# Style convolutions and a LoRA feed-forward on eight cores: the setup's transfers, edge chain and order remade

**Trace summary.** How to read it: one execution, slowest core, us unless ns; L and a number is a source line. 1 busy time by engine, 2 the same in 40 slices (tenths; PEclk the granted TensorE clock), 3 DMA queues, 4 the chain that set the end, 5 groups by cost and what they waited for, 6 DMA issues and landing times.

```text
span 112.0 us, 1923 instructions; the slowest of 8 cores (109.3 to 112.0 us)
## 1 busy us (share of the span) xinstructions
PE 105.6 (94%) x691; PEld 100.1 (89%) x691; DVE 84.1 (75%) x197; ACT 57.6 (51%) x107; POOL 10.8 (10%) x36
## 2 busy tenths in 40 slices
PE   4999869999999999999999999999999999999990
PEld 4968557999988999999999999999999999999970
DVE  5389975899999999999999969999959504433041
ACT  5152593899999829984766534745544022000000
POOL 6001520001005000006300000200100000000000
PEclk9999995999999999999999999999999999999999
DMA  3988989999400402800000910000000190003721
GB/s 97 154 217 195 206 244 296 313 307 320 189 3 0 146 0 22 341 12 0 0 6 0 325 50 0 3 6 0 0 0 0 60 315 6 0 0 136 239 116 71
DMA packets 5352, 12.30 MB, mean 110 GB/s; under 512 B 576, under 2 KB 2624, under 8 KB 5344
## 3 DMA queue, kind: packets, MB, share of 16 engines
q1 hardware_dynamic: 5344, 12.19, 35.8%
HBM read 10.09 MB, written 2.10 MB: 109 GB/s over the span
## 4 chain that ended last, share of the span: by engine, by line
PE 71%; DVE 6%; DMA 6%; ACT 6%; SPq 6%; issue 3%; ACTq 0%
PE f2B L1317 15%; PE f1B L1317 15%; PE f0B L1317 12%; PE yB L1288 8%; DMA X<-early 6%; PE qrB L1241 4%; PE qrB L1261 3%; PE tB L1301 3%; PE h0B L1288 2%; ACT WT L565 2%; PE qrB L1253 2%; PE h1B L1288 2%; PE h0B L1207 1%; PE h1B L1207 1%; DVE Y L892 1%
## 5 line engine op out<-in xcount | busy, mean ns | idle before, releaser
L1317 PE MATMUL f2B<-WT,YT 128*128 128x384 f32 x96 | 18.5, 340 | 0.0
L1317 PE MATMUL f1B<-WT,YT 128*128 128x384 f32 x96 | 18.3, 338 | 0.0
L1317 PEld LDWEIGHTS f2B<-WT,YT 128*128 128x128 f32 x96 | 16.5, 188 | 0.0
L1317 PEld LDWEIGHTS f1B<-WT,YT 128*128 128x128 f32 x96 | 16.5, 188 | 0.0
L1317 PE MATMUL f0B<-WT,YT 128*128 128x292 f32 x96 | 14.2, 298 | 0.0
L1317 PEld LDWEIGHTS f0B<-WT,YT 128*128 128x128 f32 x96 | 13.4, 189 | 0.0
L892 DVE SCALAR_TENSOR_TENSOR Y<-yB,d_all,mid 128x510 f32<-128x510 f32 x8 | 6.0, 745 | 5.5 <-ACT mid L546 4.6
L1288 PE MATMUL yB<-G,RR 128*128 128x256 f32 x72 | 9.6, 282 | 0.0
L560 ACT ACTIVATE zT<-tB 96x128 fp32r<-96x128 f32 x4 | 1.1, 269 | 16.4 <-PE tB L1324 16.4
L1288 PEld LDWEIGHTS yB<-G,RR 128*128 128x128 f32 x72 | 9.0, 189 | 0.0
L401 POOL COPY Y<-y_fix 128x2 f32<-128x2 f32 x8 | 3.8, 487 | 42.1 <-PE tB L1301 30.5
(11 more groups left out here) (179 smaller groups left out, 204.9 us busy)
## 6 DMA issues: line engine op xcount, KB each, us to landing
rows<-x SPq DMA_DIRECT2D x4, 512.0 KB, 4.3
X<-early SPq DMA_DIRECT2D x3, 512.0 KB, 6.7
rows<-ffn_w SPq DMA_DIRECT2D x2, 768.0 KB, 14.2
stage<-ffn_w SPq DMA_DIRECT2D x2, 768.0 KB, 10.9
out<-rows SPq DMA_DIRECT2D x3, 512.0 KB, 2.9
stage<-ffn_w SPq DMA_DIRECT2D x2, 584.0 KB, 10.2
X<-early SPq DMA_DIRECT2D x2, 256.0 KB, 3.7
stage<-lora_b SPq DMA_DIRECT2D x1, 384.0 KB, 3.2
```

The lines of the kernel that those rows point to most:

```text
L1317: mm = pe.matmul(fB[r][:, 0:n], YT[:, j % 2, w, c, :], WT[:, m, c, n0:n0 + n], start=(k == 0), stop=(k == FP - 1))
```

**Old kernel.**

- measured, median of 3 runs: 114.42 us (113.28 to 114.72)
- the profiled execution: 113.75 us, span 112.0 us on core 4
- spans of the cores: 109.3 to 112.0 us
- busy, core 4: PE 105.6, DVE 84.1, ACT 57.6, POOL 10.8 us
- core 4, 22 to 28 us: PE 5.94, DVE 5.77, ACT 6.00 of 6.00 us busy
- core 4, 28 to 40 us: PE 11.78, DVE 11.88, ACT 10.21 of 12.00 us busy
- core 4, 80 to 100 us: PE 20.00, DVE 9.25, ACT 5.22 of 20.00 us busy
- chain that ended last: PE 71%, DVE 6%, DMA 6%, ACT 6%, SPq 6%
- blur of V1 on POOL, L386 and L388: 12.30 to 14.00 us

**Computes.**

```python
# x (64, 64, 1024), cond (64, 128); L0 to L3 are 'same', 'upsample', 'same', 'downsample'
def layer(x, style, w, b, mw, mb, typ):           # w (64, 64, 3)
    s = style @ mw.T + mb
    weight = SCALE * w * s[:, None, :, None]
    demod = rsqrt(sum(weight * weight, axis=(2, 3)) + EPS)
    weight = weight * demod[:, :, None, None]
    if typ == 'same':       return conv_same(x, weight) + b
    if typ == 'upsample':   return blur(conv_up(x, weight) + b, 2 * blur_k, (1, 1))
    if typ == 'downsample': return conv_down(blur(x, blur_k, (2, 2)), weight) + b
y = layers 0 to 3 of x
top1 = argmax(y @ gate_w.T + expert_bias)
return x + y @ W_up.T + (lora_B[top1] @ (lora_A[top1] @ y))   # lora_A (4, 8, 1024)
```

**Modification.**

- The transfers of the setup are merged: the three taps of a layer go in one transfer with a column of zeros (before two, one for each half), h's edge tables and the ends of x in one, the tables of edge_u and edge_v in one. SP waits for no memset before them. The source of the weights' squares (conv_sq) now stands in front of h's table and of x. y's taps come in a transfer of their own.
- At the edges, h is mixed with its neighbour on VectorE (h_mix), and edge_u uses a table made on the host; GpSimd's blur of V1 and its other setup steps are gone. edge_h uses 128 partitions.
- T0 and Q0 of half 1 are scaled on VectorE, of half 0 on ScalarE, and half 1 of Q0 has a bank of its own.
- The sum of squares is two additions instead of a reduction.
- The rows of x and of the output share three buffers in a ring, and the last store goes in three pieces.
- All engines have a new order of steps.

```diff
             sp.dma_start(mod[:], early_rows["mods"]).then_inc(l_mod, 16)
+            sp.dma_start(conv_w[:], early_rows["conv_sq"]...).then_inc(l_sq, 16)
             sp.dma_start(stat32[:, H_TAB:HS_TAB, :], early_rows["h_tab"]...).then_inc(l_htab, 16)
             sp.dma_start(x_cols(0, 0)[:, 1:], early_rows["x_first0"]).then_inc(x0_landed[0], 16)
-            sp.dma_start(conv_w[:], early_rows["conv_sq"]...).then_inc(l_sq, 16)
-            sp.wait_ge(dve_zeros, 1)
-            load_taps(1, 4, 3, l_w3)
+            load_taps(1, 3, l_w3)
             sp.dma_start(x_cols(0, 1)[:, 1:], early_rows["x_first1"]).then_inc(x0_landed[1], 16)
-            load_taps(0, 3, 4, l_w1)
-            sp.dma_start(w_edge[:], early_rows["conv_edge"]...).then_inc(l_ends, 16)
-            sp.dma_start(x_edge[:]..., early_rows["x_ends"]).then_inc(l_ends, 16)
+            sp.dma_start(edge_in[:], early_rows["edge_in"]).then_inc(l_ends, 16)
             sp.dma_start(stat32[:, Q_TAB:R_TAB, :], early_rows["q_tab"]...).then_inc(l_qtab, 16)
+            load_taps(0, 3, l_w1)
             load_x(1)
-            sp.dma_start(v_tab[:], early_rows["v_tab"]...).then_inc(l_vtab, 16)
+            sp.dma_start(late_in[:], early_rows["late_in"]).then_inc(l_late, 16)
+            load_taps(2, 4, l_ytaps)
             load_ffn(0, 0)
...
             def edge_h():                                  # PE
                 pe.wait_ge(xs_edge_ready, 1)
-                for k in range(K):
-                    mm = pe.matmul(heP, flat(w_edge[:, 2 * k:2 * k + 2, :]), ends[:, :, k:k + 5, :], ...)
+                pe.matmul(heP, h_tabs[:, 0, :], ends[:, :, 0:5, :], start=True, stop=False)
+                pe.matmul(heP, h_tabs[0:C, 1, :], ends[0:C, :, 2:7, :], start=False, stop=True).then_inc(he_psum, 1)
             def edge_u():                                  # PE
-                pe.wait_ge(v1n_ready, 1)
+                pe.wait_ge(l_late, 16)
                 pe.wait_ge(he_ready, 1)
-                for k in range(3):
-                    mm = pe.matmul(ueP, flat(V1n[:, 2 * k:2 * k + 2, :]), ends[:, :, 2 - k:6 - k, :], ...)
+                pe.matmul(ueP, u_tabs[:, 0, :], h_mix[:, :, 1:5, :], start=True, stop=False)
+                pe.matmul(ueP, u_tabs[:, 1, :], h_mix[:, :, 0:4, :], start=False, stop=True).then_inc(ue_psum, 1)
...
+            def edge_h_mix():                              # DVE
+                dve.wait_ge(he_scaled, 1)
+                nc.vector.scalar_tensor_tensor(h_mix[0:C], here[0:C], BLUR[1] / BLUR[0], following[0:C], ALU.mult, ALU.add)
+                nc.vector.scalar_tensor_tensor(h_mix[C:P], following[C:P], BLUR[1] / BLUR[0], here[C:P], ALU.mult, ALU.add).then_inc(he_ready, 1)
+            def q_scale0(a):                               # DVE, a = 1
+                dve.wait_ge(e2_ready, 1)
+                dve.wait_ge(q_psum, 1)
+                nc.vector.tensor_scalar(q0(a), q0P[a], col(E2, 0, a), None, ALU.mult).then_inc(q0_ready[a], 1)
...
-            h_table_hi()                                   # ACT, the list of steps
+            square_weights()
             h_table0(0)
             h_table0(1)
-            square_weights()
+            h_table_hi()
             root()
             t_scale0(0)
-            t_scale0(1)
-            edge_taps()
             h_from_psum(0, 0)
+            scale_t(1, 0)
             split_x(1, 0)
             q_scale0(0)
-            h_columns(0, 0)
-            q_scale0(1)
+            scale_t(1, 1)
             qr_table_hi()
-            scale_t(1, 0)
-            scale_t(1, 1)
             split_x(1, 1)
+            h_from_psum(0, 1)
+            ffn_hi(0, 0)
             r_from_psum(0, 0)
             r_from_psum(0, 1)
-            ffn_hi(0, 0)
-            h_from_psum(0, 1)
...
             turn_y(0, 1)                                   # PE, the list of steps
-            make_q(2)
             conv_y(1, 0)
+            ffn(0, 2, 0, 6)
             ffn(0, 0, 0, 6)
+            ffn(0, 2, 6, 12)
             ffn(0, 0, 6, 12)
             ffn(0, 0, 12, 18)
-            ffn(0, 0, 18, 24)
+            make_r(2)
             ffn(0, 1, 0, 6)
```

More of the change, by code:

```diff
@@ L62, in adaln_ffn_kernel @@
     MOD_B, CONV_B, E_BIAS, MOD_W = B, B + L, B + 2 * L, B + 2 * L + E
+    EW = 2 * P + EDGES * 7 * B
+    LW = 5 * P
     early_rows = {}
     place = 0
[L65 to L70, removed]
+    for name, width in (("mods", MOD_W + L * C), ("conv_sq", L // 2 * K * C), ("h_tab", 4 * C), ("x_first0", S), ("taps1", (K + 1) * C),
+                        ("x_first1", S), ("edge_in", EW), ("q_tab", 4 * C), ("taps0", (K + 1) * C), ("x_pair1", 2 * S),
+                        ("late_in", LW), ("taps2", (K + 1) * C), ("x_pair2", 2 * S), ("x_pair3", 2 * S)):
+        early_rows[name] = early[place:place + P * width].rearrange("(p f) -> p f", p=P)
+        place += P * width
     assert C == 64 and P == 2 * C and T == 1024 and L == 4 and K == 3 and NW == 1060 and B % 2 == 0 and PAIRS >= 2
@@ L121, in adaln_ffn_kernel @@
             T0 = first("T0", [P, 2, 6 * C])
+            w_sq = T0[:, :, 3 * C:6 * C]
             Q0 = first("Q0", [P, 2, 4 * C])
             w2_sum = first("w2_sum", [P, L // 2, C])
-            w_sq = first("w_sq", [P, L // 2 * K, C])
-            tap_sum = first("tap_sum", [P, 4, C])
-            taps = first("taps", [P, 2, TAP0, C])
+            taps = first("taps", [P, 3, TAP0, C])
             R0 = first("R0", [P, 2, 12 * C])
@@ L179, in sems @@
             return [sem(n) for n in names.split()]
-        l_mod, l_sq, l_ends, l_lora, l_htab, l_qtab, l_vtab, l_w1, l_w3 = sems("l_mod l_sq l_ends l_lora l_htab l_qtab l_vtab l_w1 l_w3")
+        l_mod, l_sq, l_ends, l_lora, l_htab, l_qtab, l_late, l_w1, l_w3, l_ytaps = sems("l_mod l_sq l_ends l_lora l_htab l_qtab l_late l_w1 l_w3 l_ytaps")
         l_ffn = [sem(f"l_ffn{n}") for n in range(6)]
+        xr_landed = [sem(f"xr_landed{n}") for n in range(3)]
         x0_landed = [sem(f"x0_landed{a}") for a in range(2)]
-        x_landed, xr_landed = [sem("x_landed_even"), sem("x_landed_odd")], sem("xr_landed")
+        x_landed = [sem("x_landed_even"), sem("x_landed_odd")]
         out_stored = [sem(f"out_stored{p}") for p in range(2)]
@@ L200, in adaln_ffn_kernel @@
         he_psum, ue_psum, ve_psum, ye_psum = sems("he_psum ue_psum ve_psum ye_psum")
-        he_ready, ue_scaled, ue_biased, ue_ready = sems("he_ready ue_scaled ue_biased ue_ready")
+        he_scaled, he_ready, ue_scaled, ue_biased, ue_ready = sems("he_scaled he_ready ue_scaled ue_biased ue_ready")
         ve_scaled, ve_ready, ye_scaled, edges_ready = sems("ve_scaled ve_ready ye_scaled edges_ready")
         x_diff, hs_psum, h_mid, h_join, hs_tab = sems("x_diff hs_psum h_mid h_join hs_tab")
-        xs_hi, xs_lo, t_hi, t_lo, t0_ready, q0_ready = sems("xs_hi xs_lo t_hi t_lo t0_ready q0_ready")
+        xs_hi, xs_lo, t_hi, t_lo, t0_ready, q0_ready = *sems("xs_hi xs_lo t_hi t_lo"), *[[sem(f"{n}{a}") for a in range(2)] for n in ("t0_ready", "q0_ready")]
         h_psum, h_out, h_cols, h_diff, h_hi, h_lo = sems("h_psum h_out h_cols h_diff h_hi h_lo")
@@ L345, in _ @@
             sp.wait_ge(wt_lo[1], 4)
-            sp.dma_start(XR, x_rows[0]).then_inc(xr_landed, 16)
+            load_rows(0)
             sp.wait_ge(xs_lo, split_upto(1, 1))
             load_x(3)
[L349 to L356, removed]
-            last = (PAIRS - 1) % 2
-            sp.wait_ge(out_stored[last], 16 * ((PAIRS - 1) // 2 + 2))
+            load_rows(1)
+            load_rows(2)
+            for i in range(PAIRS - 1):
+                sp.wait_ge(added, 3 * (i + 1))
+                sp.dma_start(out_rows[i], rows[:, i % 3, :]).then_inc(out_stored[i % 2], 16)
+                if i == 0:
+                    sp.wait_ge(out_stored[0], 16)
+                    load_rows(3)
+            last = (PAIRS - 1) % 2
+            for r in range(3):
+                first, end = max(REG[r][0] - GA, 0), REG[r][0] + REG[r][1] - GA
+                sp.wait_ge(added, (PAIRS - 1) * 3 + r + 1)
+                sp.dma_start(out_rows[PAIRS - 1][:, first:end], rows[:, (PAIRS - 1) % 3, first:end]).then_inc(out_stored[last], 16)
+            sp.wait_ge(out_stored[last], 16 * ((PAIRS - 1) // 2 + 3))
             sp.wait_ge(out_stored[1 - last], 16 * (PAIRS // 2))
@@ L366, in _ @@
                                     base=0, pattern=[[-1, P]], channel_multiplier=1).then_inc(ident_ready, 1)
-            for t in (xs_edge[:], h_edge[:], u_edge[:], v_edge[:], h_col[:], H[:, :, OD:OD + 1], H[:, :, HW - 1:HW],
+            for t in (h_edge[:], u_edge[:], v_edge[:], h_col[:], H[:, :, OD:OD + 1], H[:, :, HW - 1:HW],
                       h_raw_cols(0, 0)[:, OD:OD + 1], h_raw_cols(0, 0)[:, HW - 1:HW],
@@ L613, in _ @@
-            q_split(2, 1)
-            h_columns(1, 1)
-            y_from_psum(1, 0)
+            h_split(1, 0)
+            ffn_hi(2, 0)
+            r_from_psum(1, 0)
+            yt_out(0, 0)
+            y_from_psum(0, 1)
+            r_split(1, 0)
```

(269 more changed lines are left out.)

206 lines of the change are left out of this document (68 added, 138 removed).

**Outcome.** Change in run time: +6.0%.

| | before | changed |
|---|---|---|
| measured, median of 5 runs | 114.09 us (113.28 to 114.72) | 120.47 us (119.62 to 121.38) |
| changed to before | | 1.0596, 95% interval 1.0534 to 1.0657 |
| spans of the cores in the profiled execution | 109.3 to 112.0 us | 115.8 to 118.7 us |
| R tables of pair 0 begin, all cores | 14.90 to 15.91 us | 17.62 to 19.10 us |
| R tables of pair 1 begin, all cores | 23.95 to 26.50 us | 30.36 to 31.98 us |

The account below looks back on a forecast made before the run. The prediction took the setup, gated by the first R table, to decide when TensorE's nearly unbroken run begins. R table 1.3 us plus clock 1.2 us made 2.5 us, 2.2%: 111.9 us, range 109.8 to 114.0 us.

Parts of the forecast that it names:

- TensorE's long run to the end: From about 35 us on, almost unbroken TensorE work the change leaves alone; the time moves by how much earlier it begins.
- strongest counter-case: From 22 to 40 us the new split order feeds TensorE worse, clock drop stays: about 115.5 us; over 2% slower: 0.09.
- The convolution of h: In the setup, h's first convolution comes up to 0.5 us later, as the squares' source stands in front of x.
- The R table of pair 0: The first R table, gate of the setup, its matmuls beginning at 15.91 us before; forecast 1.3 us sooner in all.
- the merged transfers: Setup transfers: three issues of 0.60 us less in front of pair 1 of x, 1.8 us, half taken: 0.9 us.
- the moved scaling: Before the first R table, VectorE takes one of two Q scalings, taking 0.37 us off the path.
- the edge chain: Setup's edge steps: lose GpSimd's 1.6 us blur, edge_h falls from six matmuls to four, but wait for a late transfer.
- Pair 1 of x: Setup transfer begun at 7.50 us, landing 6.69 us later; ScalarE scaled Q only after splitting it; 0.9 us expected from fewer issues.
- The clock: R's matmuls ran at a granted 0.82 and 0.75; a shorter hole before R spares the slowest core 1.2 of 1.8 us.

**Why the prediction was wrong.**

The prediction was 111.9 us, 2.2% faster, with a range to 114.0; the kernel took 120.47 us, 6.0% slower.

- **Main cause.** TensorE's long run to the end begins 6.5 us late, and what holds it up last is a step that waits for a late transfer. The new order has VectorE work out the difference of pair 2 of x before the edge's last step and the splits of pair 1, and pair 2 lands only at about 28 us. With that one line moved in the kernel before, and nothing else changed, the time is 120.6 us (ratio 1.0598, 1.0553 to 1.0644), that of the whole change. VectorE waited 4.0 to 6.9 us at that line, and the next fifteen matmuls of TensorE took 3.34 to 3.57 us instead of 2.11, at a clock that had fallen to 0.50. With the line moved back in the changed kernel the ratio fell from 1.0596 to 1.0287, 3.5 us. The setup, late as well, hides behind this wait, so the line explains the whole loss when it is added and only about half of it when it is taken away.
- **The step that failed.** The prediction took it that the setup alone decides when TensorE's long run begins, and put the steps between the first R tables and that run at nothing. It had the new order of the splits as its strongest counter-case, for 115.5 us, with 9% for any result over 2% slower, and never set a step's new place against the landing of the transfer that it waits for. VectorE, hardly idle from 22 to 40 us, was rightly read as the tight spot; a wait in its list there, 1.5 to 4.6 us on the eight cores, delays all that follows.
- **Why pair 2 lands there.** SyncE issues it behind five FFN weight transfers (two of 584 KB, three of 768 KB, 3.5 MB), in the one queue. In the changed kernel it was issued at 13.9 to 15.4 us and VectorE could go on at 28.0 to 29.7. With the transfer of the squares' source put behind x it was issued at 11.54 us on one core, and VectorE could still go on only at 27.27. All that was issued up to and with pair 2 comes to 6482 KB, 6.6 MB, and the DMA engines of core 0 moved 237 GB/s in the first 28 us, which is 6.6 MB too: the bytes ahead set the landing. The Trainium skill, "DMA: Bandwidth & Descriptors", section "Two DMAs through the same engine are not ordered", has it that within one queue of one engine descriptors start in order; the landing near 28 us for issues nearly 4 us apart agrees. That the transfer ordered ahead of the weights would land sooner wasn't tried.
- **The convolution of h, priced at up to 0.5 us later: mis-sized.** It began at 7.05 to 8.43 us instead of 6.22 to 6.63, 1.6 us later by the medians (7.9 and 6.3 us), and then took 2.53 to 3.78 us instead of 2.0. The late start comes from the transfer of the squares' source in front of x: with it behind, the convolution began at 5.75 to 6.58 us. TensorE had less to do before it, as the change also cut the modulation matmuls from 128 to 8 columns, a line that the prediction didn't price at all. Made wide again, together with the moved-back line, they let six of eight cores run the convolution in 1.99 to 2.64 us, where with the line moved back alone one core did. The clock is the likely link: the length nearly doubles, and on core 0 of the changed kernel the granted clock is 0.84 from 8 to 9 us and 0.50 from 9 to 12 us. But on six of the eight cores the profile has 1.00 throughout that stretch, so for these it isn't shown.
- **The R table of pair 0, forecast 1.3 us sooner: wrong sign.** It came 3.2 us later by the medians (15.3 to 18.5 us). The named pieces (0.9 us for the merged transfers, 0.4 us for the moved scaling, up to 0.5 us against) make 0.8 us; the rest of the 1.3 had only the edge chain behind it, without a figure. But the edge chain wasn't what the table waited for: in the kernel before, TensorE waited 0.41 us for the blur on core 4, and then 0.97 us for Q. Pair 1 of x did land in time, as forecast: no wait for it is left. But nothing came of it even with all three repairs together (the line moved back, the squares' source behind x, the matmuls wide), where the table began 0.5 us later than before. The trace of that run shows the likely reason, which no run isolates: ScalarE's list has two other steps, 0.46 and 0.71 us, between the end of Q's matmuls and its scaling of Q.
- **The clock, forecast to give back 1.2 us: wrong sign.** In the kernel before, one of eight cores lost 1.6 us to it (3.95 instead of 2.40 us for R's first ten matmuls); in the changed kernel none does there. In its place h's convolution is 0.5 to 1.8 us longer on all eight, with a lower clock on record on two of them, and four lose 0.7 to 1.3 us in the R tables of pair 1.
- **What was right:** TensorE's run from the R tables of pair 1 to the end is nearly one piece, and its delay comes out in full. The R tables of pair 1 were 6.5 us late by the medians (24.4 to 30.9 us), and the time was 6.4 us longer.
- **The parts.** The two delays hide one another. With the wait for pair 2 in place, repairing the transfers' order brought no gain that shows (120.78 us); without it, it brought 1.6 us (ratio 1.0287 to 1.0148). With the wide matmuls as well it was 114.86 us, 1.0118 (1.0035 to 1.0201). These last 1.2% are not explained. In the profiled execution of that run the median core takes 2.0 us longer than before (109.8 to 111.85 us): 0.5 us of it is there when the R tables of pair 0 begin, 0.9 us when those of pair 1 begin, and the rest comes behind. The slowest core takes only 0.9 us longer (112.0 to 112.9 us), as the core that lost 1.6 us to the clock before was the slowest. The order of the splits and of the feed-forward pieces, ScalarE's list and the row ring are left as causes; the runs don't tell them apart.

**What to carry to other kernels.**

An in-order engine's list is a list of waits: before a step is moved forward, find when the transfer that it waits for lands, by the bytes queued ahead of it and not by its issue, and what stands behind the step that doesn't need it. When two delays meet at one point, undo the later first, or the repair of the other will seem worthless. Matmuls that seem superfluous may be keeping the ones behind them fast, probably by way of the clock; after cutting them, look at the length of the matmuls behind them.

**What the runs showed that was not expected.**

- In the changed kernel, sixteen matmuls without the 120 extra columns that nobody reads (0.66 to 0.97 us in all instead of 1.10 to 1.92), ahead of a wait of 1.6 to 3.0 us for x, went with a convolution of 2.53 to 3.78 us instead of 2.0. With the transfer's order repaired and the matmuls still narrow, it took 3.78 us on one core after a wait of only 0.3 us.
- The landing of one and the same early transfer differed among the eight cores of a run by more than 1 us (h's convolution waited for x until 7.05 us on one, 8.43 us on another; with the line moved back until 6.51 and 9.05 us), and the slowest core sets the time. In the kernel before, that convolution began within 0.4 us on all cores (0.7 us in the run with the one line moved).
